# Graph attention with residual layer norm: the mean of empty rows moved from VectorE to GpSimd, heads 0 and 1 added together, last batch reordered

**Profile.** How to read it: one execution, slowest core, us unless ns; L and a number is a source line. 1 busy time by engine, 2 the same in 40 slices (tenths; PEclk the granted TensorE clock), 3 DMA queues, 4 the chain that set the end, 5 groups by cost and what they waited for, 6 DMA issues and landing times.

```text
span 604.4 us, 12271 instructions
## 1 busy us (share of the span) xinstructions
PE 594.0 (98%) x4506; PEld 523.0 (87%) x4506; DVE 534.6 (88%) x1203; ACT 329.6 (55%) x1143; POOL 52.8 (9%) x56
## 2 busy tenths in 40 slices
PE   9999999999999999999999999999999999999994
PEld 5778989989898898989889898898989889898994
DVE  2986998989989899898989989899898989989696
ACT  1476356573655637656473655666455563655533
POOL 2200020010202002020010202002020100100001
PEclk8999999999999999999999999999999999999998
DMA  7738034034261412434035241522434042040001
GB/s 212 192 136 283 1 62 162 23 51 142 54 226 37 126 63 57 157 54 157 19 72 191 53 157 34 132 81 36 158 53 158 19 89 107 15 158 1 19 1 36
DMA packets 33613, 57.21 MB, mean 95 GB/s; under 512 B 1545, under 2 KB 26377, under 8 KB 31505
## 3 DMA queue, kind: packets, MB, share of 16 engines
q1 hardware_dynamic: 24672, 47.40, 23.1%
q0 software_dynamic: 8448, 8.39, 9.3%
q10 hardware_dynamic: 432, 0.63, 0.3%
HBM read 59.55 MB, written 5.26 MB: 107 GB/s over the span
## 4 chain that ended last, share of the span: by engine, by line
PE 95%; DVE 2%; ACT 1%; issue 1%; POOL 0%; POOLq 0%; DVEq 0%
PE ps_head L569 74%; PE ps_proj L564 18%; DVE W L732 1%; PE ps_misc L465 1%; PE ps_head L480 1%; PE ps_misc L546 1%; PE ps_rows L507 0%; ACT G L372 0%; PE ps_misc L537 0%; PE ps_proj L472 0%; PE ps_head L486 0%; DVE acc L761 0%; DVE acc L870 0%; DVE acc L769 0%; PE ps_misc L498 0%
## 5 line engine op out<-in xcount | busy, mean ns | idle before, releaser
L569 PEld LDWEIGHTS ps_head<-G,W 128*128 128x128 f32 x4096 | 468.3, 192 | 33.6 <-issue 33.4
L569 PE MATMUL ps_head<-G,W 128*128 128x129 f32 x4096 | 470.4, 275 | 0.0
L732 DVE SCALAR_TENSOR_TENSOR W<-C_bc,cols,adj 128x512 f32<-128x512 f32 x480 | 342.2, 775 | 0.0
L382 ACT ACTIVATE z<-ps_head,row_inv 128x128 f32<-128x128 f32 x508 | 145.2, 369 | 250.9 <-DVE row_inv L750 250.9
L372 ACT ACTIVATE G<-ps_proj,cols 128x128 f32<-128x128 f32 x480 | 131.5, 412 | 0.2 <-PE ps_proj L564 0.2
L564 PE MATMUL ps_proj<-V,xT 128*128 128x512 f32 x256 | 121.1, 594 | 0.0
L761 DVE TENSOR_TENSOR acc<-z,acc 128x512 f32<-128x512 f32 x111 | 75.9, 684 | 0.1
L564 PEld LDWEIGHTS ps_proj<-V,xT 128*128 128x128 f32 x256 | 43.7, 192 | 31.2 <-issue 31.2
L747 DVE TENSOR_SCALAR row_sum<-ps_head 128x4 f32<-128x4 f32 x127 | 20.1, 158 | 43.9 <-PE ps_head L569 43.7
L313 POOL TENSOR_TENSOR rstd<-var_eps,small 128x4 f32<-128x4 f32 x15 | 15.4, 1029 | 494.1 <-DVE var_eps L792 494.1
L750 DVE RECIPROCAL row_inv<-row_sum 128x4 f32<-128x4 f32 x127 | 22.6, 178 | 4.4
(11 more groups left out here) (77 smaller groups left out, 102.2 us busy)
## 6 DMA issues: line engine op xcount, KB each, us to landing
C_bc<-rows_dram SPq DMA_DIRECT2D x15, 1536.0 KB, 8.8
adj<-in_adjT POOLq DMA_DIRECT2D x16, 512.0 KB, 5.8
C_bc<-rows_dram SPq DMA_DIRECT2D x15, 512.0 KB, 5.2
x_in<-in_x SPq DMA_DIRECT2D x16, 256.0 KB, 2.8
out<-result SPq DMA_DIRECT2D x15, 256.0 KB, 2.4
xT<-in_xT SPq DMA_DIRECT2D x3, 1024.0 KB, 11.0
C_bc<-first_dram SPq DMA_DIRECT2D x1, 1024.0 KB, 6.4
rows_dram<-rows SPq DMA_DIRECT2D x4, 256.0 KB
```

The source lines that it names most:

```text
L382: a = act.activation(z[h % 2][:, ic, :], head_out(h, slice(0, D))[:, ic // 2, ic % 2, :], ACT.Copy, scale=row_inv[h % 2][:, ic:ic + 1])
L569: return pe.matmul(ps_head[n % 2][:, ic // 2, o:o + COLS], W[n % NP][:, jc, ic * P:(ic + 1) * P], G[(n // H) % 2][:, jc, n % H, :], start= ...
L732: dve.scalar_tensor_tensor(out=W[n % NP][:, jc, :], in0=C, scalar=t_cols[:, jc, h:h + 1], in1=adj[b % 3][:, jc, :], op0=ALU.max, op1=ALU.m ...
```

**Timings so far.**

- time, median of 3 runs: 608.23 us (608.2 to 608.56)
- the profiled execution's own time, its span: 606.19 us, 604.4 us
- TensorE (PE) busy: 594.0 us, 98% of the span
- TensorE weight load (PEld): 523.0 us, 87%
- VectorE (DVE) busy: 534.6 us, 88%
- ScalarE (ACT) busy: 329.6 us, 55%
- GpSimd (POOL) busy: 52.8 us, 9%
- chain that ended last, by engine: PE 95%, DVE 2%, ACT 1%, issue 1%
- granted TensorE clock, mean: 0.993 of full speed

**Reference program.**

```python
feat_proj = (feats @ fc_w + fc_b).reshape(bs, n, HEADS, dim).transpose(0, 2, 1, 3)
logits = feat_proj @ q_w + q_b + swapaxes(feat_proj @ k_w + k_b, -1, -2)
masked = leaky_relu(logits + (1.0 - adj_mat[:, None]) * NEG, negative_slope=0.01)
out = softmax(masked) @ feat_proj            # per head, 512x512 @ 512x128
out = concat_of_heads(out) @ fp_w + fp_b + feats
x = layernorm(x + sigmoid(out))
```

**Patch.** GpSimd multiplies the mean (broadcast over the four chunks) by the empty-row flags (broadcast over the features) into a new tile mean_term, and adds it to x_const. It does so once the flags of a batch exist, and makes x_const of the next batch after that. VectorE's four mean steps are gone. Its first addition of a batch is now z of head 0 plus z of head 1, at head 1, and x_const is added in a step of its own: after head 5, after head 7 in batch 0, after head 2 in the last batch. In the last batch the statistics, the variance and the shift of the batch before come one head later. The last store is split: chunk 3 is issued by SyncE, chunk 2 by ScalarE.

```diff
@@ -91,6 +91,7 @@
         G = [sb(f"G{n}", [P, NC, H, COLS]) for n in range(2)]
         W = [sb(f"W{n}", [P, NC, N]) for n in range(NP)]
         x_const = [sb(f"x_const{n}", [P, NC, D]) for n in range(2)]
+        mean_term = sb("mean_term", [P, NC, D])
         z = [sb(f"z{n}", [P, NC, D]) for n in range(2)]
         acc = [sb(f"acc{n}", [P, NC, D]) for n in range(2)]
         row_sum = sb("row_sum", [P, NC])
@@ -124,6 +125,7 @@
         s_rst = sem("rows_stored")
         s_C = [[sem(f"C_broadcast{n}_{part}") for part in range(2)] for n in range(2)]
         s_out = [sem(f"out_stored{n}") for n in range(2)]
+        s_out_act = sem("last_out_chunk_stored")
 
         s_warm = sem("warm_operand_ready")
         s_set = sem("vector_setup_steps")
@@ -154,7 +156,9 @@
         s_proj_a = sem("proj_copied_by_scalar")
         s_proj_v = sem("first_proj_copied_by_vector")
         s_gcol = sem("sum_column_ready")
-        s_xconst = sem("x_const_ready")
+        s_xconst = sem("x_const_steps")
+        s_empty = sem("empty_row_ready")
+        s_mterm = sem("mean_term_ready")
         s_w = sem("weight_chunks_ready")
         s_head = sem("head_in_psum")
         s_sum = sem("row_sum_steps")
@@ -184,14 +188,14 @@
         out_v = out.rearrange("b (c p) d -> b p c d", p=P)
 
 
-        STEPS = H + 1
-
-        def mean_after(b):
-            return 6 if b == 0 else 5
+        STEPS = H
+
+        def const_after(b):
+            return H - 1 if b == 0 else 2 if b == LAST else 5
 
         def acc_steps(b, h):
 
-            return STEPS * b + h + 1 + (h > mean_after(b))
+            return STEPS * b + max(h, 1) + (h > const_after(b))
 
         def units_by_scalar(b, u):
 
@@ -265,14 +269,13 @@
                 if b > 0:
                     sp.wait_ge(s_res, b)
                     sp.dma_start(out_v[b - 1], result[(b - 1) % 2][:]).then_inc(s_out[(b - 1) % 2], 16)
-            for half in range(2):
-                sp.wait_ge(s_res_h, half + 1)
-                if half == 1:
-                    sp.wait_ge(s_res_v, 1)
-                sp.dma_start(out_v[LAST][:, 2 * half:2 * half + 2, :],
-                             result[LAST % 2][:, 2 * half:2 * half + 2, :]).then_inc(s_out[LAST % 2], 16)
+            sp.wait_ge(s_res_h, 1)
+            sp.dma_start(out_v[LAST][:, 0:2, :], result[LAST % 2][:, 0:2, :]).then_inc(s_out[LAST % 2], 16)
+            sp.wait_ge(s_res_v, 1)
+            sp.dma_start(out_v[LAST][:, 3, :], result[LAST % 2][:, 3, :]).then_inc(s_out[LAST % 2], 16)
             sp.wait_ge(s_out[0], 16 * (BATCHES // 2))
             sp.wait_ge(s_out[1], 16 * (BATCHES // 2 + 1))
+            sp.wait_ge(s_out_act, 16)
 
         @block.gpsimd
         def _(pool):
@@ -282,9 +285,21 @@
             def residual(b):
                 pool.wait_ge(s_x[b % 3], 16 * (b // 3 + 1))
                 if b > 1:
-                    pool.wait_ge(s_acc, acc_steps(b - 2, 0))
+                    pool.wait_ge(s_acc, STEPS * (b - 2) + const_after(b - 2) + 1)
                 pool.tensor_tensor(x_const[b % 2][:], x_in[b % 3][:], out_const[:].unsqueeze(1).broadcast_to([P, NC, D]),
                                    ALU.add).then_inc(s_xconst, 1)
+
+
+            def neighbourless(b):
+                pool.wait_ge(s_mean, b // GROUP + 1)
+                pool.wait_ge(s_empty, b + 1)
+                if b > 0:
+                    pool.wait_ge(s_xconst, 2 * b)
+                pool.tensor_tensor(mean_term[:], mean_out[(b // GROUP) % 2][:, b % GROUP, :].unsqueeze(1).broadcast_to([P, NC, D]),
+                                   empty_row[b % 2][:].unsqueeze(2).broadcast_to([P, NC, D]), ALU.mult).then_inc(s_mterm, 1)
+                pool.wait_ge(s_mterm, b + 1)
+                pool.wait_ge(s_xconst, 2 * b + 1)
+                pool.tensor_tensor(x_const[b % 2][:], x_const[b % 2][:], mean_term[:], ALU.add).then_inc(s_xconst, 1)
 
             pool.wait_ge(s_small, 16)
             load_adj(0)
@@ -304,6 +319,7 @@
                     if b > 0:
                         pool.wait_ge(s_w, H * NC * b)
                     load_adj(b + 2)
+                neighbourless(b)
                 if b < LAST:
                     residual(b + 1)
                 if b > 0:
@@ -357,7 +373,7 @@
             def copy_mean(group):
                 act.wait_ge(s_mean_ps, group + 1)
                 if group > 1:
-                    act.wait_ge(s_acc, STEPS * GROUP * (group - 1))
+                    act.wait_ge(s_mterm, GROUP * (group - 1))
                 act.activation(mean_out[group % 2][:], ps_misc[:].rearrange("p (b d) -> p b d", b=GROUP), ACT.Copy,
                                scale=1.0 / N).then_inc(s_mean, 1)
 
@@ -455,6 +471,8 @@
                     a = act.activation(result[LAST % 2][:, ic, :], y[:, ic, :], ACT.Identity,
                                        bias=mean_rstd[:, ic:ic + 1], scale=rstd[:, ic:ic + 1])
                 a.then_inc(s_res_h, 1)
+            act.wait_ge(s_res_h, 2)
+            act.dma_start(out_v[LAST][:, 2, :], result[LAST % 2][:, 2, :]).then_inc(s_out_act, 16)
 
         @block.tensor
         def _(pe):
@@ -742,34 +760,30 @@
                     dve.wait_ge(s_sum, 2 * n)
                 sums = head_out(h, slice(D, COLS))
                 if h == 0:
+                    if b > 1:
+                        dve.wait_ge(s_mterm, b - 1)
                     dve.tensor_scalar(empty_row[b % 2][:].rearrange("p (a c m) -> p a c m", a=2, m=1), sums, 0.0, None,
-                                      ALU.is_equal)
+                                      ALU.is_equal).then_inc(s_empty, 1)
                 dve.tensor_scalar(row_sum[:].rearrange("p (a c m) -> p a c m", a=2, m=1), sums, TINY, None,
                                   ALU.max).then_inc(s_sum, 1)
                 dve.wait_ge(s_sum, 2 * n + 1)
                 dve.reciprocal(row_inv[h % 2][:], row_sum[:]).then_inc(s_sum, 1)
 
             def add_head(b, h):
+                if h == 0:
+                    return
                 dve.wait_ge(s_z, H * b + h + 1)
-                if h == 0:
-                    dve.wait_ge(s_xconst, b + 1)
+                if h == 1:
                     if b > 1:
                         dve.wait_ge(s_tanh, b - 1)
+                    dve.tensor_tensor(acc[b % 2][:], z[0][:], z[1][:], ALU.add).then_inc(s_acc, 1)
                 else:
                     dve.wait_ge(s_acc, acc_steps(b, h) - 1)
-                base = x_const[b % 2] if h == 0 else acc[b % 2]
-                dve.tensor_tensor(acc[b % 2][:], z[h % 2][:], base[:], ALU.add).then_inc(s_acc, 1)
-                if h == mean_after(b):
-                    add_mean(b)
-
-            def add_mean(b):
-                dve.wait_ge(s_acc, acc_steps(b, mean_after(b)))
-                dve.wait_ge(s_mean, b // GROUP + 1)
-                for ic in range(NC):
-                    n = dve.scalar_tensor_tensor(out=acc[b % 2][:, ic, :], in0=mean_out[(b // GROUP) % 2][:, b % GROUP, :],
-                                                 scalar=empty_row[b % 2][:, ic:ic + 1], in1=acc[b % 2][:, ic, :],
-                                                 op0=ALU.mult, op1=ALU.add)
-                n.then_inc(s_acc, 1)
+                    dve.tensor_tensor(acc[b % 2][:], z[h % 2][:], acc[b % 2][:], ALU.add).then_inc(s_acc, 1)
+                if h == const_after(b):
+                    dve.wait_ge(s_xconst, 2 * b + 2)
+                    dve.wait_ge(s_acc, acc_steps(b, h))
+                    dve.tensor_tensor(acc[b % 2][:], x_const[b % 2][:], acc[b % 2][:], ALU.add).then_inc(s_acc, 1)
 
 
             def statistics(b):
@@ -827,11 +841,12 @@
                     elif b > 0:
                         add_head(b - 1, H - 1)
                     if b > 0:
-                        if h == 3:
+                        late = b == LAST
+                        if h == 3 + late:
                             statistics(b - 1)
-                        if h == 4:
+                        if h == 4 + late:
                             variance(b - 1)
-                        if h == 5:
+                        if h == 5 + late:
                             shift(b - 1)
                     if b == 0:
                         if h == 0:
```

**Outcome.** Run time went up by 4.0%.

The changed kernel takes 632.24 us (median; 631.84 to 632.32) against 608.51 us (608.2 to 608.56) before: ratio 1.0402, 95% interval 1.0385 to 1.0419. It is 23.7 us slower.

A forecast was written before the change was run, and what follows sets the result against it. TensorE was taken to bound the kernel, with 95% of the chain of waits. The terms 12 + 3.5 - 0.7 were given as about +15 to +17 us, for a forecast of 624.5 us, range 612 to 632.

The forecast's parts named there:

- TensorE bounds, and less work for VectorE frees nothing by itself: Whole kernel: 95% of the chain of waits lies on TensorE, so dropping VectorE's mean additions (1.14 us a batch) gains nothing.
- VectorE stands still while GpSimd adds: Weights after head 0: VectorE stops during each of three GpSimd operations, losing 3.84 us before the row sums of head 1.
- TensorE then waits 1.2 us a batch for z of head 1: At head 3, which overwrites that bank: z of head 1 moves from 325.26 to 328.4, head 3 could start at 327.2.
- Eight batches lose it in full; in six, other TensorE work hides half or more; 12 us: Batches 1 to 14: eight take the whole 1.2 us wait, six hide it by work between heads 0 and 3; some 12 us.
- The last batch waits for the addition of heads 0 and 1, 1.1 us by the order alone and 3.5 with GpSimd's operations ahead of it, less 0.7 at the end: Last batch: z of head 2 waits for that addition behind weights, some 3.5 us; moved mean and statistics return about 0.7.
- Strongest way to the other side, 607.5 us, if the third operation slid past head 1's row sums: Slack of 1.9 us holds everywhere, last batch hides its wait, only the shorter tail remains: 607.5 us; faster had 0.06.

**Why the forecast of slower was right and its size was not.**

Of the 23.7 us, batches 1 to 14 lost 19.6, the last batch 3.8 and batch 0 0.4. The main cause is that GpSimd's two new operations, with the one that it already had behind them, run beside the weights after head 0 and hold VectorE up by 2.84 us there (5.55 us for four chunks, 2.71 undisturbed). VectorE is what heads 0 to 4 of a batch can least spare. The same GpSimd work put into the kernel before, without any other edit, took 639.95 us; the changed kernel with the mean back on VectorE took 609.48; with GpSimd's mean work moved beside the weights of head 5, behind x_const of the next batch, it took 609.66. The kernel before had medians of 608.22 and, beside the last two, 606.36 us. The forecast was 624.5 us, at most 632.0. Its terms, 12 us in batches 1 to 14 and 3.5 - 0.7 in the last, add to 14.8 us, that is 623.0; the 624.5 lies above its own sum.

- *TensorE bounds, and less work for VectorE frees nothing by itself.* Right. Four steps of 1.14 us a batch went, and no batch became shorter; the chain of waits, 95% TensorE before, has 32% on VectorE after.
- *VectorE stands still while GpSimd adds.* Right, but it was priced at GpSimd's whole 1.28 us each, 3.84 for three. The three held-up chunks show about 0.8, 1.0 and 1.0, 2.84 in all, while GpSimd's own spans read 1.03, 1.61 and 1.72. In batch 8 the second of them starts at 333.85, beside a VectorE chunk that ends at 334.32, so the two longer ones probably include a wait for that chunk; no run shows this by itself. The Trainium skill, "SBUF — State Buffer", section "Who interferes with whom", says that a VectorE instruction with two SBUF inputs contends with a GpSimd instruction that reads SBUF. The weights are such an instruction (C_bc and adj), and these traces agree: 2.71 us alone, 4.53 beside two GpSimd operations, 5.55 beside three.
- *TensorE then waits 1.2 us a batch for z of head 1.* The sum is near the measured 1.43 us by luck: the delay was priced 1.0 us too high, and a second place was left out. z of head 1 came 2.23 us late and not 3.1, against the same 1.9 us of slack. The wait at head 1 is 0.31 to 0.32 us of idle time and 0.58 us in all; the other 0.85 us arise at head 3, where ScalarE copies the next batch's projection only after the late scaling. With these copies put ahead of the scaling, an ordinary batch lost 0.58 us and the kernel took 621.24. The forecast followed VectorE's delay to the first wait behind it and no farther, though nothing let VectorE catch up before head 5.
- *Eight batches lose it in full; in six, other TensorE work hides half or more; 12 us.* This step failed, and it is the one that put the time out of the range: the 14 batches lost 19.6 us, 7.6 of the 8.9 us by which the loss exceeded the sum. Eight lost 1.43 or 1.44 each, 11.5 us where 9.6 were counted. In batches 1, 5 and 9 (0.7 each) the extra matmuls did hide half. In batches 2, 6 and 10 the extra matmuls, the mean's, themselves wait for sums that ScalarE makes behind the late scalings, up to 1.8 us: these three lost 2.0 each, 6.0 us, more than an ordinary batch. (This is read from the trace's waits, 5.3 us in three, none before; no run took that wait away alone.) The six lost 8.1 us in all where 2.4 were counted. Other work on the bounding engine hides a delay only if its own inputs don't come through the delayed chain.
- *The last batch waits for the addition of heads 0 and 1, 1.1 us by the order alone and 3.5 with GpSimd's operations ahead of it, less 0.7 at the end.* The mechanism was right, the sizes were not. The wait is 2.17 us, and 1.40 with the mean on VectorE, so the order alone gives most of it and GpSimd adds 0.8. To it come 1.6 us of lower clock, which the forecast did not have: the four heads behind the wait took 16.17 us at a granted clock of 0.60 and then 0.92, against 14.53 at 1.00 in two kernels that had the same wait, the one with GpSimd's mean work four heads later and the one with ScalarE's copies ahead of head 3's scaling. In all the last batch took 3.8 us more than before where 2.8 were forecast. With that addition alone put ahead of the weights it took 34.21 us and not 37.17. From TensorE's last matmul to the end the changed kernel needs 7.76 us (622.64 to 630.4) against 8.14 before (596.26 to 604.4): 0.4 us gained by the reordered end, not 0.7.
- *Strongest way to the other side, 607.5 us, if the third operation slid past head 1's row sums.* It didn't: all three ran beside the four chunks. With x_const of the next batch made ahead of the flags, only two of them stood there; the kernel still lost 0.42 us in an ordinary batch and took 619.52, so even that would not have led to 607.5.

Not settled is why the clock fell behind the 2.17 us wait in some runs and not in others. In the profiled executions it was 0.60 after it in the changed kernel and about 0.8 with x_const of the next batch made first, and stayed at 1.00 with GpSimd's mean work later in the batch and with the copies ahead of head 3's scaling.

**What to carry to other kernels.**

Work taken from a busy engine and given to an idle one was not free here, where both read SBUF together: price it as time of the first engine, in the place where it will run. Then ask where that engine has slack. With x_const of the next batch made ahead of the flags, the same two operations cost batches 1 to 14 6.9 us behind the flags (511.5 us against 504.6) and nothing four heads later (503.8). Follow a delay until the delayed engine next sits idle, through every in-order queue that it feeds, and don't stop at the first wait.

**What the runs showed of the hardware.**

- A GpSimd addition of 128x512 beside VectorE's weights cost VectorE less than GpSimd's span shows when it followed another GpSimd operation: 1.0 us of spans of 1.6 to 1.7. A lone one in the kernel before cost 1.29 us (4.00 less 2.71), its whole span of 1.28.
- GpSimd's multiplication of two broadcast operands took 1.03 us for 128x512, and the addition of one broadcast operand 1.28 where no other 128x512 operation of GpSimd stood ahead of it, both beside VectorE's weights.
- Behind one idle stretch of 2.17 us, after more than 10 us of full work, TensorE was granted 0.60 of its clock for the next 3.5 us in one kernel and 1.00 in two others with the same order of work in the last batch: 1.6 us between them (16.17 against 14.53 us for four heads).
- The start, up to the first batch's flags, took between 22.2 and 26.1 us in the traces of this study; without comparing batch by batch, the 2.2 us between the two profiled executions would have been laid to the change.
